# A Toeplitz matrix read from four copies of its kernel rows by four loads

**Profile.** The page is one execution under the profiler, slowest core; times in us unless marked ns, Lnnn a source line. Parts: engine busy times, 40 slices in busy tenths (PEclk is TensorE's granted clock), DMA queues, the critical chain, the costliest instruction groups (busy, mean ns, idle before and its releaser), DMA issues.

```text
span 167.9 us, 4831 instructions
## 1 busy us (share of the span) xinstructions
PE 117.2 (70%) x1908; PEld 85.8 (51%) x1908; DVE 124.4 (74%) x375; ACT 107.5 (64%) x191; POOL 65.6 (39%) x103
## 2 busy tenths in 40 slices
PE   0026975998583888899999989867249866665540
PEld 0025654995451676676877767734027443334430
DVE  6699999825936334559889798796687999999831
ACT  3596399600466556587777856826758989997420
POOL 8389992001663001024344264042110555555552
PEclk9999998589879569999999999999855999998555
DMA  4880589300000000000000000000000000010000
GB/s 82 263 318 19 147 266 425 125 4 0 0 0 4 0 0 4 4 2 4 4 2 4 4 4 0 4 0 0 4 0 2 2 31 31 31 35 31 31 31 31
DMA packets 3583, 8.18 MB, mean 49 GB/s; under 512 B 645, under 2 KB 1798, under 8 KB 3434
## 3 DMA queue, kind: packets, MB, share of 16 engines
q1 hardware_dynamic: 3386, 7.07, 12.3%
q10 hardware_dynamic: 176, 0.82, 1.5%
HBM read 6.75 MB, written 1.13 MB: 47 GB/s over the span
## 4 chain that ended last, share of the span: by engine, by line
DVE 36%; PE 34%; ACT 18%; issue 4%; POOL 3%; DMA 2%; SPq 1%; DVEq 0%; POOLq 0%
PE PA L740 15%; PE PB L740 13%; ACT Tz L363 7%; DVE st L484 6%; DVE sm L683 5%; DVE U L675 5%; DVE U L696 3%; ACT x L304 2%; PE PB L943 2%; DMA cbd<-drow 2%; ACT U L324 2%; DVE mv L487 2%; DVE U L613 2%; DVE Tz L595 2%; ACT KM L314 1%
## 5 line engine op out<-in xcount | busy, mean ns | idle before, releaser
L363 ACT ACTIVATE Tz<-PA 128x2048 f32<-128x2048 f32 x16 | 30.1, 1879 | 15.6 <-PE PA L740 15.6
L595 DVE TENSOR_SCALAR Tz<-Tz 128x1024 f32<-128x1024 f32 x32 | 21.6, 698 | 12.1 <-ACT Tz L363 12.1
L740 PE MATMUL PA<-QT,KM 32*128 32x128 f32 x512 | 20.5, 300 | 3.6 <-ACT Tz L363 3.6
L740 PEld LDWEIGHTS PA<-QT,KM 32*128 32x128 f32 x512 | 17.4, 202 | 7.6 <-issue 7.6
L943 PE MATMUL PB<-Ws,U 128*128 128x128 f32 x64 | 12.0, 334 | 11.3 <-ACT U L434 11.2
L740 PE MATMUL PB<-Tz,vx 128*32 128x128 f32 x512 | 18.0, 281 | 1.2 <-DVE Tz L595 1.2
L249 POOL COPY vx<-Vc 128x128 f32<-128x128 f32 x16 | 8.6, 537 | 23.2 <-PE PB L740 22.5
L943 PEld LDWEIGHTS PB<-Ws,U 128*128 128x128 f32 x64 | 8.5, 166 | 14.6 <-ACT U L434 14.6
L304 ACT ACTIVATE x<-x,nb,rs 128x128 f32<-128x128 f32 x20 | 8.7, 514 | 10.8 <-POOL nb L262 10.8
L740 PEld LDWEIGHTS PB<-Tz,vx 128*32 128x32 f32 x512 | 13.3, 112 | 3.9 <-DVE Tz L595 1.7
L740 PE MATMUL PB<-x1T,Ws 128*128 128x256 f32 (+1 forms) x24 | 12.4, 604 | 3.6 <-ACT Vc L317 2.5
(11 more groups left out here) (107 smaller groups left out, 268.2 us busy)
## 6 DMA issues: line engine op xcount, KB each, us to landing
Tz<-kpad SPq DMA_DIRECT2D x1, 2048.0 KB, 10.8
x<-xrev SPq DMA_DIRECT2D x4, 256.0 KB, 4.1
x1T<-ctxT SPq DMA_DIRECT2D x2, 512.0 KB, 7.7
xp<-xprm SPq DMA_DIRECT2D x1, 1024.0 KB, 12.9
out<-U SPq DMA_DIRECT2D x8, 128.0 KB, 1.9
Wf<-wfn ACTq DMA_DIRECT2D x1, 768.0 KB, 4.8
Ws<-heads_w SPq DMA_DIRECT2D x1, 384.0 KB, 6.9
rowsB<-rows SPq DMA_DIRECT2D x1, 192.0 KB, 6.4
```

The costliest lines, as they stand in the source:

```text
L363: a.activation(Eb[:, h:h + 2, :].rearrange("p u k -> p (u k)"), PA[:, :], ACT.Exp, scale=float(DH) ** -0.5).then_inc(exped, 1)
L595: v.tensor_scalar(Eb[:, u % 4, :], Eb[:, u % 4, :], E50, EM50, ALU.min, ALU.max).then_inc(clipped, 1)
L740: return t.matmul(o, l, r, start=start, stop=stop)
```

**Starting point.**

| what | us |
|---|---|
| time, median of 3 runs (lowest to highest) | 167.99 (167.67 to 168.63) |
| the profiled execution's own time | 169.66 |
| its span, first to last instruction | 167.9 |
| busy: DVE, PE, ACT, POOL | 124.4, 117.2, 107.5, 65.6 |
| issue of xp (1,024 KB), and from issue to landing | 19.55, 12.9 |
| issue of Wf (768 KB) to landing | 4.8 |
| first evacuations of ACT behind the issue of Wf: KT, Vc | 18.61 to 19.21, 20.04 to 20.64 |
| convolution on PE, in the chain that ended last | 30.08 to 36.70 |

**Computes.**

```python
def _L0_attn_ref(x, log_A, B_param, C_param, D_param, log_dt, ln_gamma, ln_beta, W_out, b_out):
    xn = (x - mu) / jnp.sqrt(var + LN_EPS) * ln_gamma + ln_beta
    dt = jnp.exp(log_dt)
    dA = jnp.exp(-jnp.exp(log_A) * dt[:, None])
    dB = B_param * dt[:, None]
    def step(h, u):                       # 128 steps in time
        h = dA * h + dB * u[..., None]
        y = jnp.einsum('dn,bdn->bd', C_param, h) + D_param * u
        return (h, y)
    ...
    y = jnp.einsum('btd,ed->bte', y, W_out) + b_out
    return residual + y
```

**Patch.**

`kpad` gets a leading axis of four copies. Each of the four stores writes all four copies. The load of Tz becomes four loads of 32 partitions, each out of its own copy: two on SP's queue, two on ACT's. ACT waits for the stores before its two, which stand ahead of its load of Wf.

```diff
-        kpad = nc.dram_tensor("kpad", [4, KROWS * 32], f32, kind="Internal").ap()
+        kpad = nc.dram_tensor("kpad", [4, 4, KROWS * 32], f32, kind="Internal").ap()
...
-        zrow = sb("zrow", [4, (L - 1) * 32])
+        zrow = sb("zrow", [16, (L - 1) * 32])
...
         def store_kernel(eng, c):
 
-            eng.dma_start(kpad[c:c + 1, (L - 1) * 32:].rearrange("a (q n) -> (a q) n", q=8),
-                          KS[32 * c:32 * c + 8, :, :].rearrange("q r d -> q (r d)")).then_inc(kp_dma, 16)
+            eng.dma_start(kpad[:, c, (L - 1) * 32:].rearrange("g (q n) -> q g n", q=8),
+                          KS[32 * c:32 * c + 8, :, :].rearrange("q r d -> q (r d)").unsqueeze(1)
+                          .to_broadcast([8, 4, 512])).then_inc(kp_dma, 16)
+
+        def load_toeplitz(eng, g):
+
+            eng.dma_start(Tz[32 * g:32 * g + 32, :, :, :].rearrange("p c r d -> p c (r d)"),
+                          bass.AP(kpad.tensor, 4 * g * KROWS * 32 + 32 * 32 * g,
+                                  [[32, 32], [KROWS * 32, 4], [1, L * 32]])).then_inc(tz_dma, 16)
...
-            sp.dma_start(kpad[:, 0:(L - 1) * 32], zrow[:, :]).then_inc(kz_dma, 16)
+            sp.dma_start(kpad[:, :, 0:(L - 1) * 32].rearrange("g c n -> (g c) n"), zrow[:, :]).then_inc(kz_dma, 16)
...
             sp.wait_ge(kp_dma, 16 * 4)
-            sp.dma_start(Tz[:, :, :, :].rearrange("p c r d -> p c (r d)"),
-                         bass.AP(kpad.tensor, 0, [[32, 128], [KROWS * 32, 4], [1, L * 32]])).then_inc(tz_dma, 16)
+            load_toeplitz(sp, 0)
+            load_toeplitz(sp, 1)
             sp.dma_start(xp[:, :, :], xprm).then_inc(ld_xp, 16)
...
             for c in range(2, 4):
                 store_kernel(act, c)
+            act.wait_ge(kp_dma, 16 * 4)
+            load_toeplitz(act, 2)
+            load_toeplitz(act, 3)
             act.dma_start(Wf[:, :, :], wfn).then_inc(ld_f, 16)
             keys_evac(0)
...
-            pe.wait_ge(tz_dma, 16)
+            pe.wait_ge(tz_dma, 16 * 4)
             for c in range(32):
```

**Estimate beforehand.** The path to the convolution bounds the kernel: Wf landing at 30.3 us, then weight sum 1.75 and matmul 0.56, starts it at 32.6 instead of 30.08, 2.5 us late, giving 170.3 us (168.7 to 172.0).

**Outcome.** The kernel now needs 4.5% more time.

The changed kernel takes 176.81 us (median of 4 runs, 174.13 to 177.0); the kernel before, on the same chip, 167.83 us. The ratio is 1.045, with a 95% interval of 1.030 to 1.061: slower. The profiled execution took 176.68 us, with a span of 174.9 us against 167.9.

A forecast was written before the change was run, and what follows sets the result against it.

The forecast's parts named there:

- The Toeplitz load is not what the kernel waits for: Before the convolution: the load lands at 29.9 us, 0.15 before PE is free; ScalarE sets the start, so faster loading shortens nothing.
- Two new delays on the way to the convolution, the larger counts: Before the convolution: ScalarE's wait puts it at 31.1 us, Wf queued behind Toeplitz at 32.6; they overlap, 2.5 us late.
- The weights' landing at 30.3 us: Wf, queued behind 1 MB of Toeplitz, lands at 30.3 us; weight sum (1.75) and its matmul (0.56) follow before the convolution.
- The start: Start of the transfers Wf's landing waits for: 19.5 us, with ScalarE's wait for the fourfold stores ending at 19.4.
- The rate: DMA rate until Wf lands: 13.6 us at the 270 GB/s average, 9 us at the best slices' 400 GB/s.
- The bytes: Bytes before Wf's end: about 2,048 KB, plus Wf's 768 KB, plus an equal 768 KB part of xp.
- Four copies for a faster read: Strongest way to no loss: quick reads land Wf by 27.5 us, shifts start on time; 168.0 us; chance within 0.5% 0.12.

**Why the prediction was right in direction and wrong in size.**

The forecast was 170.3 us (168.7 to 172.0); the kernel took 176.81.

**The Toeplitz load is not what the kernel waits for: right for the change, untried as a rule.** The forecast said that a faster load shortens nothing, since the single load landed 0.15 us before PE was free. In the changed kernel the last part landed at 31.0 us and the convolution began at 37.53. But no run had Tz land earlier, counted from the evacuation of the taps, than the kernel before, so that a faster load gains nothing is not shown.

**Two new delays on the way to the convolution, the larger counts: right.** One was ACT, blocked until the stores had landed; its shifts began 2.0 us late, where 1.0 was forecast. The other was the feed-forward weights, queued behind the Toeplitz loads; their sum stands before the convolution on PE. That second one ended last: DVE waited 10.92 us for them, and the convolution started at 37.53 us instead of 30.08. These 7.45 us are the loss: the span grew by 7.0, and 4.5% of 167.83 us are 7.6. From the weights' landing to the convolution it took 2.4 us, about as forecast.

**The weights' landing at 30.3 us: this is the step that failed.** They landed at 35.11, 4.8 us later. The forecast let about 3,584 KB pass from 19.5 us on and took 10.8 us for it, between 13.6 by the average rate of the kernel before and 9 by its best slices. All three terms were too small:

- The start, 1.1 us. The first Toeplitz load was issued at 20.64. The forecast gave the stores, four times as large, until 19.4; they ended at 20.62, although the taps were ready 0.6 us earlier than before. With one copy in memory the stores took 1.48 us instead of 3.67.
- The rate, 2.7 us. From 20.64 to 35.11 us the Toeplitz loads, the weights and xp, 3,840 KB, went at 272 GB/s on average. That is the average of the kernel before, 270, which the forecast had as its slow bound, and not the 340 that 10.8 us stand for. While the one load over 128 partitions was under way in the kernel before, all DMA moved 338 GB/s on average; while the four new loads were, 259.
- The bytes, 1.0 us. The forecast let 768 KB of xp go beside the weights; all 1,024 had landed before them, at 34.9 us.

**What the loss is made of.** The main cause is the order of the transfers: the weights, whose sum PE needs before the convolution, came behind Toeplitz loads that started later and went slower, and so landed at 35.11 us instead of 22.7. With the weights alone moved back ahead of ACT's wait, the convolution came 3.5 us earlier after the taps, and then PE waited for Tz; the kernel took 173.88 us, which by time can't be told from 176.81. With one copy instead of four alone it came 2.6 us earlier. With both it stood 2.0 us behind the kernel before, at 172.39 us, and Tz was what PE waited for. So 3.5, 2.6 and 2.0 make up the 8.0 us (but for rounding) that were lost from taps to convolution, each of the first two the same with and without the other. These parts are read from one execution each. By time the weights' place is clear with one copy: the runs took 174.35 to 175.59 us with the weights behind the loads and 170.29 to 173.84 with them ahead.

**What the forecast had no term for.** Moving the weights back didn't bring the old time, because Tz itself then came too late. A reason that the runs show is where each load writes. With all four loads on one queue and ACT undisturbed, all DMA moved 208 GB/s on average while loads of 32 neighbouring partitions were under way, and the kernel took 176.99 us; with every fourth partition instead of neighbours it was 324 GB/s and 169.45 us, 1.013 of the kernel before. The rows read changed with the partitions. But in the changed kernel, with the four loads divided by block of channels, each into all 128 partitions and reading rows with the old step of 32 elements, the rate rose too, from 259 to 312 GB/s. The Trainium skill, page "SBUF — State Buffer", section "Door 1: The DMA port swizzle", says that 32 neighbouring partitions reach 8 of 16 ports and gives 189 GB/s for them at 1 MiB. The trace agrees, with 199 on average between 27 and 36 us, when little but the loads on the one queue was left. In the changed kernel, with loads on two queues in flight, this cost less: the loads over all 128 partitions brought the convolution 1.9 us nearer to the taps, though the time, 175.47 us, can't be told from 176.81.

**Four copies for a faster read: nothing.** The last Toeplitz load landed 10.0 us after its issue from four copies and 9.5 us from one.

What stays open: with loads into partitions 0 to 63 on one queue and 64 to 127 on the other, the changed kernel moved 259 GB/s while they were under way, above the 208 with neighbouring partitions on one queue and below the 312 with loads over all 128 partitions. What held it there wasn't tried. Loads into every fourth or into all partitions on two queues with the weights ahead were not tried either, so how much of the last 2.0 us is the destination and how much the two queues is not shown.

**What to carry to other kernels.**

What is queued behind a load may be what the next stage waits for: before moving a transfer, list what stands behind it on its queue and who needs that first. Divide a load along the bytes within a partition, or give each part partitions from all over, rather than 32 neighbours; read the rate beside the busy share, as busy engines moved half as much here. For a queue of several transfers, take the average rate of a whole stretch, not its best slice: here the average of the kernel before, 270 GB/s, was met again, with 272.

**What the runs showed of the hardware.**

- The DMA engines' busy share was 1.0 at 201 GB/s and at 446 GB/s alike; what differed was which 32 partitions each load wrote, and with them the rows it read.
- Four stores of 64 KB out of 8 partitions each landed 3.67 us after the last issue, four of 16 KB after 1.48; the engines stood at 0.38 to 0.50 busy and 66 to 107 GB/s between 17 and 20 us with the larger ones.
- The Trainium skill, page "DMA: Bandwidth & Descriptors", section "Issuing engines are not separate DMA queues", says that transfers of all issuers run on the same 16 engines and interleave. The traces fit that: with the loads on two queues, one copy and the weights ahead as before, the last Toeplitz load landed 12.43 us after its issue, where the one load on one queue had taken 10.8. As each load also wrote 32 neighbouring partitions, what the second queue alone did is not shown.
